# Whole key buffers, equal score halves, five query tiles, eight weight slots and new orders in a fused FFN and attention kernel

## The chip, the cores and the metric

The kernel runs on one core of a Trainium2 chip. The metric is the device time of one execution in microseconds (us). Beside it stands the span: the time from the first to the last instruction of the profiled execution. The engines are PE (TensorE, matmul), DVE (VectorE), ACT (ScalarE), POOL (GpSimd) and SP (SyncE, which issues all DMAs here).

## The reference, cut to what matters

```python
# x: 2 x 1024 x 512, float32; 16 query heads, 4 key heads, D = 128; HID = 1408
xn = layernorm(x)
qkv = einsum('bsh,oh->bso', xn, w_qkv)              # q, k, v = split(qkv)
q, k = layernorm(q) * g + b, layernorm(k) * g + b    # over D, each with its own g and b
q, k = rope(q), rope(k)
scores = einsum('bhqd,bhkd->bhqk', q, k) / sqrt(128) # causal; four query heads share a key head
s = einsum('bsd,od->bso', softmax(scores) @ v, w_o)
gate, up = silu(qlinear(xn, wq_gate)), qlinear(xn, wq_up)     # int32 weights less 128, scaled
g = silu(qlinear(gate * up, wq_down))
out = x + s * g
```

All products are float32: each operand is split into a high and a low part in PE's rounded float32, and three products (high-high, high-low, low-high) are added up in PSUM. The FFN drops the products with the low part of its weights if the kernel finds at run time that all of them are zero.

## The kernel before

**The FFN stage** comes first. The 16 token tiles of 128 rows form four groups of four. Each group runs over 11 chunks c of 128 hidden columns: gate and up products (`hidden`, L542), silu on ACT (L342), the product of both on DVE (L457), its high part on ACT (L349), its low part on POOL (L220), and the down product (`down`, L557) of the chunk before. The 33 weight tiles stand in `WEIGHTS` in the order gate 0, up 0, gate 1, up 1, down 0, gate 2, up 2, down 1, gate 3 and so on, numbered 0 to 32. Each is loaded once by SP (`load_raw`, L244) into one of four raw slots, becomes a high part on ACT (`high_of_weight`, L309) and a low part on DVE (`low_of_weight`, L413), and stays. A slot is free for tile r when the low part of tile r-4 is made. Even tiles' low parts are OR-ed on DVE (L425) and odd ones squared on ACT (L317) to find out whether any is not zero. SP's order at the start is: four tiles of x, raw tiles 0 to 3, the scales, tiles 4 to 7, 8 and 9, x tile 4, tiles 10 to 12, the store of the first group's transposed x (2 MB, L256), then tile 13 and on. ACT's order around it is: silu(0), high parts 6 and 7, high part of h(0), squares 1, 3, 5 and 7, high parts 8 to 12, squares 9 and 11, high parts 13 and 14, silu(1). From chunk 6 on, the attention weights pass through the same raw slots (`high_of_staged`, L325; L430), become two parts in two `stage` buffers and are stored in DRAM (L251).

The up part of chunk 2 is the sixth product in three PSUM banks `gu`, so it waits for silu(1), which reads the third.

**The attention stage** makes eight passes `it` (two batches of four key heads). A pass has eight token tiles n and these steps. `qkv` n: projection of tile n on PE (L1360, L1361, 24 matmuls), copies on ACT (L1176, L1179), low part of v on DVE (L1239). `stats`, `nbias`, `norm`, `scale`, `shift`, `rope`: layernorm and rotation by way of DVE (L1246 to L1251), POOL (L1132, L1135), DVE (L1259), ACT (L1186), DVE (L1265, L1266), POOL (L1142, L1143, L1151) and DVE (L1272 to L1278). `turn` n: transposes on PE (L1368), high parts on ACT (L1197, L1198), low parts on DVE (L1283, L1284). `S` u.h: scores of query tile u, head h, against (u+1)*128 keys (L1378), the minimum on DVE (L1297), exp on ACT (L1205). `sums`, `row`, `spread`: the sums' inverse on POOL (L1159), by DMA to DRAM and back to all partitions as `lb` (L1084, L1091). `T` u.j: transposes of weights (L1391), high part on ACT (L1217), low part on DVE (L1304). `PV` u.j (L1402). `a` u: scaling on DVE (L1311), parts on ACT (L1224) and POOL (L1165). `out` u: the output product (L1417) and its sum on DVE (L1322), and in the last pass of a batch the gate and x (L1326, L1328) and the store.

Each engine follows an order written out by hand, as a table of words such as `S4.2>` (the step for the next pass). `PE_OPENING` and its like hold the first two passes, `PE_PERIOD` passes 2 to 5 with their overlaps, `PE_CLOSING` the last. The steps S, qkv and turn take turns on the two slots of `s_ps`: a step waits until the one two before it has been read. Keys of tiles 0 to 3 have two buffers (`k_low`), of tiles 4 to 7 one (`k_high`), so ACT's `turn` of tiles 4 to 7 waits for the last score of the pass before. Queries have a ring of six tiles. The scores of tile 4 are products of 512 and of 128 columns in two banks:

```python
for part in range(u // HALF + 1):
    c1 = min(cols(u) - part * HALF * P, HALF * P)
    for n, (qp, kp) in enumerate(((0, 0), (0, 1), (1, 0))):
        keys = k_high[:, kp, 0:c1] if part else k_low[:, it % 2, kp, 0:c1]
```

Of the kernel before, what the change touches and what calls it, by code (L numbers as in the profile page):

```python
# [29 lines left out]
P = 128  # L30
# [49 lines left out]
def ffn_stage(nc, semaphores, dram, scratch):  # L80
# [4 lines left out]
    RAW_RING, STAGE_RING, X_RING, H_RING, GU_RING = 4, 2, 2, 2, 3  # L85

    ctx = ExitStack()
    with ctx:
# [43 lines left out]
        raw_in = [sem(f"raw_in{i}") for i in range(RAW_RING)]  # L132
# [40 lines left out]

        def raw_tile(r):
            return raw[:, r % RAW_RING, :].rearrange("p (c n) -> p c n", c=KC)
# [56 lines left out]
        def sp_program(sp, beside_last):  # L232
            def load_x(k):
                if k >= TPG + X_RING:
                    sp.wait_ge(turned, k - X_RING + 1)
                sp.dma_start(x_tile(k), x[k]).then_inc(x_semaphore(k), 16)

            def load_raw(r):
                if r >= RAW_RING:
                    sp.wait_ge(lo_done, r - RAW_RING + 1)  # L240
                dst = raw[:, r % RAW_RING, :]
                if r < len(WEIGHTS):
                    kind, c = WEIGHTS[r]
# [21 lines left out]
            for r in weights_in(-1)[:RAW_RING]:  # L265
                load_raw(r)
# [4 lines left out]
            for r in weights_in(-1)[RAW_RING:]:  # L271
                load_raw(r)
# [31 lines left out]
        def act_program(act):  # L304
            def high_of_weight(i):
                if i == 0:
                    act.wait_ge(consts_zero, 5)
                act.wait_ge(raw_in[i % RAW_RING], 16 * (i // RAW_RING + 1))
# [290 lines left out]
Q_RING = 6  # L599
# [52 lines left out]
qkv0 qkv1 qkv2 qkv3 qkv4 turn0 S0.0 S0.1 turn1 S0.2 S0.3 S1.0 S1.1 S1.2 T0.0 S1.3 qkv5 T1.0 T1.1 turn2 qkv6 S2.0  # L652
PV0.0 S2.1 turn3 S2.2 S2.3 S3.0 S3.1 T2.0 T2.1 S3.2 S3.3 PV1.0 qkv7 PV1.1 turn4 T2.2 out0 S4.0 PV2.0 S4.1 T3.0
T3.1 turn5 PV2.1 out1 S4.2 PV2.2 T3.2 T3.3 S4.3 PV3.0 S5.0 S5.1 PV3.1 T4.0 T4.1 S5.2 PV3.2 PV3.3 S5.3 out2 turn6
T4.2 PV4.0 PV4.1 T4.3 T4.4 PV4.2 S6.0 S6.1 T5.0 T5.1 PV4.3 S6.2 PV4.4 out3 PV5.0 T5.2 T5.3 turn7 S6.3 PV5.1
PV5.2 PV5.3 T5.4 T5.5 S7.0 S7.1 PV5.4 T6.0 PV5.5 S7.2 T6.1 T6.2 S7.3 qkv0> qkv1> T6.3 T6.4 PV6.0 qkv2> PV6.1
qkv3> out4 PV6.2 T6.5 T6.6 turn0> PV6.3 out5 S0.0> S0.1> PV6.4 S0.2> T7.0 turn1> PV6.5 PV6.6 T7.1 T7.2 S0.3>
S1.0> PV7.0 T7.3 PV7.1 T7.4 S1.1> T7.5 S1.2> PV7.2 PV7.3 S1.3> turn2> T7.6 PV7.4 qkv4> S2.0> T7.7 T0.0> PV7.5
S2.1> qkv5> PV7.6 S2.2> PV7.7 S2.3> out6 PV0.0> T1.0> T1.1> turn3> qkv6> S3.0> PV1.0> T2.0> T2.1> S3.1> S3.2>
# [191 lines left out]
def attention_stage(nc, semaphores, ffn, dram, scratch, out):  # L851
# [5 lines left out]
    with ctx:  # L857
# [649 lines left out]
```

## Time and profile before

| what | value |
|---|---|
| median of 3 runs | 1345.33 us (1344.91 to 1350.14) |
| the profiled execution | 1348.42 us |
| its span | 1346.6 us |
| PE, DVE, ACT, POOL busy | 97%, 74%, 57%, 42% of the span |
| mean granted clock of PE | 0.992 |

Busy time is what the profile records; matmuls are pipelined, so the time of one matmul in a row is longer than the distance to the next. A row of the chain of waits says what ended last at that time: the work itself or a transfer. "7.00 <-ACT hf L342" behind a row means that the engine was idle 7.00 us before it and what ended that.

### The profile page before, as it was taken

The numbers are of one execution on the slowest core, as the hardware profiler recorded it, in microseconds if no ns is written. First come the engines' busy times: TensorE is split into PE (matmuls) and PEld (weight loads), VectorE is DVE, ScalarE is ACT, GpSimd is POOL, SyncE is SP. The second block draws the span as 40 slices with busy tenths as digits, with TensorE's granted clock in tenths as the row PEclk, the third lists the DMA queues.
The fourth block names the chain that finished last, engine by engine and source line by source line (L and its number), as shares of the span: only waits on it lengthen the run. The fifth ranks groups of instructions, "written<-read, shape, count | busy, mean of one in ns | idle before, by whom it ended". The sixth has DMA issues, their size and how long they took to land.

```text
span 1346.6 us, 21116 instructions
## 1 busy us (share of the span) xinstructions
PE 1304.7 (97%) x6982; PEld 1106.3 (82%) x6982; DVE 994.4 (74%) x2475; ACT 773.2 (57%) x1668; POOL 562.1 (42%) x601
## 2 busy tenths in 40 slices
PE   6899999998999999999999999999999999999998
PEld 5677888877888888888888888888888888888876
DVE  6844453227987886878788989897887778687996
ACT  5734343226665566566566655665575657565762
POOL 1222222226535463544445535544554545345432
PEclk9899999998999999999999999999999999999999
DMA  6639676230251271136113733452144126203332
GB/s 199 210 139 329 253 285 228 82 98 23 72 142 56 64 200 59 25 87 197 45 33 98 226 95 104 133 148 64 48 135 117 48 64 183 77 9 79 118 94 94
DMA packets 117454, 160.15 MB, mean 119 GB/s; under 512 B 18528, under 2 KB 68192, under 8 KB 116832
## 3 DMA queue, kind: packets, MB, share of 16 engines
q1 hardware_dynamic: 117344, 158.77, 39.2%
q8 instruction: 58, 0.95, 0.3%
q14 instruction: 52, 0.43, 0.1%
HBM read 120.86 MB, written 37.88 MB: 118 GB/s over the span
## 4 chain that ended last, share of the span: by engine, by line
PE 87%; DVE 6%; issue 2%; DMA 2%; ACT 1%; POOL 1%; SPq 0%; ACTq 0%; DVEq 0%; POOLq 0%
PE s_ps L1378 14%; PE a_ps L1402 13%; PE y_ps L1417 13%; PE s_ps L1360 13%; PE gu L542 12%; PE t_ps L1391 9%; PE s_ps L1361 6%; PE y L557 5%; PE s_ps L1368 2%; DVE pT L1304 1%; DVE pbuf L1297 1%; DMA raw<-in_wg 1%; DMA wqkvT_scratch<-stage 1%; DVE yacc L1326 1%; DMA xt<-xT_scratch 0%
## 5 line engine op out<-in xcount | busy, mean ns | idle before, releaser
L1217 ACT CAST pT<-t_ps 128x512 fp32r<-128x512 f32 x288 | 164.8, 587 | 149.2 <-PE t_ps L1391 119.7
L1360 PE MATMUL s_ps<-wT,xt 128*128 128x512 f32 x672 | 238.8, 396 | 0.3 <-DMA xt<-xT_scratch 0.3
L1304 DVE TENSOR_TENSOR pT<-t_ps,pT 128x512 fp32r<-128x512 f32 x288 | 195.2, 685 | 41.7 <-ACT pT L1217 40.1
L1297 DVE CUSTOM_DVE_ANT_0 pbuf<-s_ps,hide 128x128 f32<-128x128 f32 (+7 forms) x256 | 191.4, 750 | 37.6 <-PE s_ps L1378 34.9
L1205 ACT ACTIVATE pbuf<-pbuf,least 128x128 f32<-128x128 f32 (+7 forms) x256 | 199.2, 782 | 6.7 <-DVE least L1297 6.7
L1378 PE MATMUL s_ps<-k_low,q 128*128 128x512 f32 (+3 forms) x768 | 195.2, 369 | 6.9 <-DVE k_low L1284 3.3
L1417 PE MATMUL y_ps<-woT,aT 128*128 128x512 f32 x768 | 187.8, 393 | 1.2 <-DVE yacc L1322 0.9
L1361 PE MATMUL s_ps<-wT,xt 128*128 128x256 f32 x672 | 188.0, 280 | 0.0
L1402 PE MATMUL a_ps<-pT,v_low 128*128 128x512 f32 x624 | 176.6, 403 | 0.5 <-DVE pT L1304 0.5
L1417 PEld LDWEIGHTS y_ps<-woT,aT 128*128 128x128 f32 x768 | 141.6, 188 | 31.2 <-issue 1.9
L1391 PE MATMUL t_ps<-ident,pbuf 128*128 128x128 f32 x1152 | 156.3, 274 | 5.7 <-DVE pT L1304 5.6
L1378 PEld LDWEIGHTS s_ps<-k_low,q 128*128 128x128 f32 x768 | 131.1, 192 | 29.7 <-DVE k_low L1284 4.5
L1391 PEld LDWEIGHTS t_ps<-ident,pbuf 128*128 128x128 f32 x1152 | 133.4, 141 | 23.8 <-DVE pT L1304 6.1
L1360 PEld LDWEIGHTS s_ps<-wT,xt 128*128 128x128 f32 x672 | 126.2, 188 | 27.5 <-DVE least L1297 0.5
L1165 POOL TENSOR_TENSOR aT<-lb,aT 128x512 fp32r<-128x512 f32 x64 | 103.5, 1618 | 91.1 <-ACT aT L1224 90.7
L1142 POOL TENSOR_TENSOR heads<-heads,rows 128x512 f32<-128x512 f32 x61 | 79.3, 1300 | 146.0 <-DVE heads L1266 145.9
L220 POOL TENSOR_TENSOR hT<-hf,hT 128x512 fp32r<-128x512 f32 x44 | 59.6, 1355 | 190.1 <-ACT hT L349 190.1
L1186 ACT ACTIVATE heads<-heads,nbias,rstd 128x128 f32<-128x128 f32 x305 | 124.2, 486 | 16.9 <-DVE nbias L1259 16.9
L1159 POOL TENSOR_TENSOR linv<-lsum,minus_one 128x4 f32<-128x4 f32 x64 | 72.4, 1131 | 141.3 <-ACT pbuf L1205 140.5
L1361 PEld LDWEIGHTS s_ps<-wT,xt 128*128 128x128 f32 x672 | 126.5, 188 | 0.7
L1402 PEld LDWEIGHTS a_ps<-pT,v_low 128*128 128x128 f32 x624 | 109.8, 189 | 19.8 <-DVE pT L1304 1.3
L1151 POOL TENSOR_TENSOR rotated<-heads,sin_sb 128x320 f32<-128x320 f32 x122 | 106.2, 893 | 21.8 <-DVE heads L1278 17.6
(129 smaller groups left out, 2216.2 us busy)
## 6 DMA issues: line engine op xcount, KB each, us to landing
xt<-xT_scratch SPq DMA_DIRECT2D x56, 512.0 KB, 4.2
wT<-wqkvT_scratch SPq DMA_DIRECT2D x48, 512.0 KB, 7.4
woT<-woT_scratch SPq DMA_DIRECT2D x32, 512.0 KB, 6.1
lb<-l_scratch SPq DMA_DIRECT2D x64, 256.0 KB, 4.5
wqkvT_scratch<-stage SPq DMA_DIRECT2D x24, 512.0 KB, 3.3
xT_scratch<-xT SPq DMA_DIRECT2D x4, 2048.0 KB, 7.1
woT_scratch<-stage SPq DMA_DIRECT2D x16, 512.0 KB, 2.9
raw<-in_wqkv SPq DMA_DIRECT2D x24, 256.0 KB, 4.1
```

What stands on the lines that cost most here:

```text
L542: last = pe.matmul(out, w[:, c, wp, k, :], xT[:, g % 2, :, xp, k, :], start=at == 0, stop=at == len(products) - 1)
L1186: last = act.activation(y, y, ACT.Identity, bias=nbias[:, n % 2, h:h + 1], scale=rstd[:, n % 2, h:h + 1])
L1205: act.activation(weights(it, u, h), weights(it, u, h), ACT.Exp, bias=least[:, n % SUM_RING, h:h + 1], scale=-1.0, accum_out=lsum[:, n % SU ...
L1217: act.copy(pT[:, k % PT_RING, 0, :], t_ps[:, k % 2, :]).then_inc(pthi_done, 1)
L1297: dve.tensor_tensor_reduce(weights(it, u, h), s_ps[:, slot, 0:cols(u)], hide[:, NST * P - cols(u):], 1.0, HIDDEN, ALU.add, ALU.min, accum_ ...
L1304: dve.tensor_tensor(pT[:, k % PT_RING, 1, :], t_ps[:, k % 2, :], pT[:, k % PT_RING, 0, :], ALU.subtract).then_inc(ptlo_done, 1)
L1360: pe.matmul(s_ps[:, slot, 0:REP * D], lhs, wT[:, wp, c, 0:REP * D], start=first, stop=final)
L1361: last = pe.matmul(s_ps[:, slot, REP * D:KV_COLS], lhs, wT[:, wp, c, REP * D:], start=first, stop=final)
L1378: last = pe.matmul(s_ps[:, slot, part * 512:part * 512 + c1], q_place(it, u, qp)[:, h, :], keys, start=n == 0, stop=n == 2)
L1391: last = pe.transpose(t_ps[:, k % 2, h * P:(h + 1) * P], weights(it, u, h)[:, j * P:(j + 1) * P], ident[:, :])
L1402: last = pe.matmul(a_ps[:, :], v_place(it, j, vp), pT[:, k % PT_RING, pp, :], start=j == 0 and n == 0, stop=j == u and n == 2)
L1417: last = pe.matmul(y_ps[:, :], aT[:, ap, h, i % A_RING, :], woT[:, wp, h, :], start=at == 0, stop=at == len(products) - 1)
```

## The change

- FFN: eight slots for the weight tiles. Slots 4 to 7 are the halves of the two `stage` buffers, which stay unused until the weights are done. A tile waits for the low part of the tile eight before it, and SP issues tiles 0 to 7 ahead of the scales. The staged attention tiles keep four slots; the first two wait for the last weight's low part. x tiles 4 and 5 wait for the transpose of tile 0 and 1.
- Keys of all eight tiles have two buffers (`keys`); ACT's wait for the last score of the pass before is gone. The query ring has five tiles. `v_high` and `v_low` change places in SBUF.
- The scores of query tiles 4 to 7 are made in two equal pieces, each in its bank; DVE's minimum reads both in one instruction.
- New tables for the opening and the closing on all five engines; the period's tables stay.

```diff
+    WEIGHT_RING = RAW_RING + 2 * STAGE_RING
+            return r % WEIGHT_RING if r < len(WEIGHTS) else (r - len(WEIGHTS)) % RAW_RING
+            if slot >= RAW_RING:
+                return stage[:, (slot - RAW_RING) // 2, (slot - RAW_RING) % 2].bitcast(F32)
-                if k >= TPG + X_RING:
-                    sp.wait_ge(turned, k - X_RING + 1)
+                if k >= TPG:
+                    sp.wait_ge(turned, k - (X_RING if k >= TPG + X_RING else TPG) + 1)
-                if r >= RAW_RING:
-                    sp.wait_ge(lo_done, r - RAW_RING + 1)
+                if raw_before(r) is not None:
+                    sp.wait_ge(lo_done, raw_before(r) + 1)
-            for r in weights_in(-1)[:RAW_RING]:
+            for r in weights_in(-1):
                 load_raw(r)
+                if j < STAGE_RING:
+                    act.wait_ge(lo_done, len(WEIGHTS))
-Q_RING = 6
+Q_RING = 5
-qkv0 qkv1 qkv2 qkv3 qkv4 turn0 S0.0 S0.1 turn1 S0.2 S0.3 S1.0 S1.1 S1.2 T0.0 S1.3 qkv5 T1.0 T1.1 turn2 qkv6 S2.0
-PV0.0 S2.1 turn3 S2.2 S2.3 S3.0 S3.1 T2.0 T2.1 S3.2 S3.3 PV1.0 qkv7 PV1.1 turn4 T2.2 out0 S4.0 PV2.0 S4.1 T3.0
+qkv0 qkv1 qkv2 qkv3 turn0 S0.0 S0.1 S0.2 S0.3 turn1 qkv4 T0.0 S1.0 S1.1 S1.2 S1.3 turn2 qkv5 S2.0 T1.0 PV0.0
+S2.1 qkv6 PV1.0 S2.2 T1.1 turn3 S2.3 out0 S3.0 S3.1 PV1.1 T2.0 S3.2 qkv7 PV2.0 S3.3 T2.1 T2.2 turn4 out1 S4.0
...
-PV5.2 PV5.3 T5.4 T5.5 S7.0 S7.1 PV5.4 T6.0 PV5.5 S7.2 T6.1 T6.2 S7.3 qkv0> qkv1> T6.3 T6.4 PV6.0 qkv2> PV6.1
+PV5.2 PV5.3 PV5.4 qkv0> T6.0 T6.1 qkv1> PV5.5 out3 T6.2 turn7 T6.3 qkv2> S7.0 PV6.0 T6.4 qkv3> S7.1 PV6.1 S7.2
...
-PV7.0 PV7.1 PV7.2 T7.4 T7.5 out5 T7.6 T7.7 PV7.3 PV7.4 PV7.5 PV7.6 PV7.7 out6 out7
+T7.1 T7.2 PV7.0 T7.3 T7.4 PV7.1 PV7.2 T7.5 PV7.3 T7.6 PV7.4 T7.7 PV7.5 PV7.6 PV7.7 out6 out7
...
-qkv0 stats0 qkv1 nbias0 stats1 scale0 stats2 nbias1 qkv2 rope0 scale1 qkv3 stats3 nbias2 turn0 qkv4 rope1 S0.0
+qkv0 stats0 nbias0 stats1 scale0 nbias1 qkv1 stats2 qkv2 rope0 scale1 nbias2 qkv3 turn0 S0.0 scale2 S0.1 rope1
+S0.2 S0.3 stats3 turn1 rope2 nbias3 qkv4 S1.0 S1.1 S1.2 S1.3 T0.0 stats4 turn2 scale3 S2.0 qkv5 nbias4 a0 stats5
...
-spread4 row5 load2 spread5 store1 row6 spread6 load3 store2 load4 store3 row7 spread7 load5 store4 load6 store5
+spread4 load2 row5 store1 spread5 load3 row6 store2 store3 load4 load5 spread6 store4 row7 spread7 store5 load6
...
+        keys = sb("keys", [P, 2, 2, S], F32R)
+        def pieces(u):
+            return 1 if u < HALF else 2
+        def scores(slot, u):
+            if pieces(u) > 1 and u < UNITS - 1:
+                return s_ps[:, slot, :].rearrange("p (b n) -> p b n", b=2)[:, :, 0:cols(u) // 2]
+            return s_ps[:, slot, 0:cols(u)]
-                    if n >= HALF and it > 0:
-                        act.wait_ge(s_done, s_count(it - 1, UNITS - 1, REP - 1) + 1)
-                    dve.tensor_tensor_reduce(weights(it, u, h), s_ps[:, slot, 0:cols(u)], hide[:, NST * P - cols(u):],
+                    dve.tensor_tensor_reduce(in_pieces(weights(it, u, h), u), scores(slot, u), in_pieces(hide[:, NST * P - cols(u):], u),
-                    for part in range(u // HALF + 1):
-                        c1 = min(cols(u) - part * HALF * P, HALF * P)
+                    width = cols(u) // pieces(u)
+                    for part in range(pieces(u)):
+                                             keys[:, it % 2, kp, part * width:(part + 1) * width],
```

## Rows read from the trace of the kernel before

**Rows 1.** The page: busy time, share of the span, instructions.

```profile
PE 1304.7 (97%) x6982; PEld 1106.3 (82%) x6982; DVE 994.4 (74%) x2475; ACT 773.2 (57%) x1668; POOL 562.1 (42%) x601
```

**Rows 2.** Table by stage: stretch, length, busy PE, PEld, DVE, ACT, POOL, clock, DMA share, rate.

```profile
314.00:332.00 18.00, 13.48 (x68) 12.03 (x66) 13.65 (x60) 14.40 (x42) 11.99 (x15) 0.72 0.01 1
332.00:346.00 14.00, 12.86 (x76) 10.77 (x75) 13.06 (x44) 5.80 (x16) 9.83 (x11) 1.00 0.47 132
...
430.00:460.00 30.00, 28.82 (x172) 23.88 (x171) 26.42 (x77) 16.54 (x42) 15.68 (x18) 1.00 0.24 54
...
486.00:527.00 41.00, 41.00 (x235) 35.67 (x235) 32.53 (x80) 25.32 (x54) 17.20 (x19) 1.00 0.53 152
...
557.00:685.00 128.00, 127.81 (x728) 110.67 (x727) 101.77 (x278) 80.51 (x181) 61.19 (x65) 1.00 0.33 91
```

**Rows 3.** Chain of waits, 14 to 60 us: start, us, what.

```profile
25.50 0.72 ACT gbuf L317 x2
26.23 0.62 ACT wgT L309
...
29.54 8.85 DMA raw<-in_wg
...
39.13 0.58 ACT hf L342
```

**Rows 4.** Timeline of the FFN's start: start, us, engine, line, operation, count, idle before.

```profile
16.37 0.68 DVE L413 SCALAR_TENSOR_TENSOR wgT<-raw,wgT 128x512 fp32r<-128x512 int32 x1
...
23.12 0.33 SPq L244 DMA_DIRECT2D raw<-in_wd  x1
...
27.97 0.43 SPq L256 DMA_DIRECT2D xT_scratch<-xT  x1
...
39.76 5.49 PE L542 MATMUL gu<-xT,wuT 128*128 128x512 f32 x12 [7.00 <-ACT hf L342]
...
41.97 1.47 POOL L220 TENSOR_TENSOR hT<-hf,hT 128x512 fp32r<-128x512 f32 x1 [11.44 <-ACT hT L349]
...
45.47 2.98 PE L557 MATMUL y<-wdT,hT 128*128 128x512 f32 x12
```

**Rows 5.** Timeline of PE, pass 1: heads of query tiles 4, 5 and 6.

```profile
492.03 0.85 PE L1378 MATMUL s_ps<-k_low,q 128*128 128x512 f32 x3
492.72 0.44 PE L1378 MATMUL s_ps<-k_high,q 128*128 128x128 f32 x3
493.00 1.06 PE L1391 MATMUL t_ps<-ident,pbuf 128*128 128x128 f32 x8
...
495.63 0.85 PE L1378 MATMUL s_ps<-k_low,q 128*128 128x512 f32 x3
...
496.68 0.85 PE L1402 MATMUL a_ps<-pT,v_low 128*128 128x512 f32 x3
...
513.30 0.85 PE L1378 MATMUL s_ps<-k_low,q 128*128 128x512 f32 x3
...
514.53 0.86 PE L1402 MATMUL a_ps<-pT,v_low 128*128 128x512 f32 x3
```

**Rows 6.** Timeline of the start of attention, pass 0.

```profile
311.63 1.71 POOL L1151 TENSOR_TENSOR rotated<-heads,sin_sb 128x320 f32<-128x320 f32 x2
...
312.56 2.04 ACT L1186 ACTIVATE heads<-heads,nbias,rstd 128x128 f32<-128x128 f32 x5 [2.12 <-DVE nbias L1259]
...
314.64 0.49 DVE L1278 TENSOR_TENSOR heads<-heads,rotated 128x320 f32<-128x320 f32 x1
...
317.69 0.71 PE L1368 MATMUL s_ps<-ident,heads 128*128 128x128 f32 x5
...
330.14 0.63 PE L1360 MATMUL s_ps<-wT,xT 128*128 128x512 f32 x1
```

**Rows 7.** Groups of DVE by line and shape: count, busy us, mean ns, idle before.

```profile
L1297 DVE CUSTOM_DVE_ANT_0 pbuf<-s_ps,hide 128x640 f32<-128x640 f32 x32 | 26.1, 815 | 0.6 <-PE s_ps L1378 0.6
...
L1272 DVE TENSOR_TENSOR yacc<-yacc,cos_sb 128x640 f32<-128x640 f32 x3 | 2.5, 819 | 0.0
```

More of the change, by code:

```diff
@@ L131, in ffn_stage @@
         scales_in = sem("scales_in")
-        raw_in = [sem(f"raw_in{i}") for i in range(RAW_RING)]
+        raw_in = [sem(f"raw_in{i}") for i in range(WEIGHT_RING)]
         x_in = [sem(f"x_in{i}") for i in range(TPG)]
@@ L172, in weight_place, with raw_slot, raw_uses, raw_before @@
             return (wgT if kind == "g" else wuT)[:, c, part]
+        def raw_slot(r):
+            return r % WEIGHT_RING if r < len(WEIGHTS) else (r - len(WEIGHTS)) % RAW_RING
+        def raw_uses(r):
+            return sum(raw_slot(q) == raw_slot(r) for q in range(r + 1))
+        def raw_before(r):
+            return max((q for q in range(r) if raw_slot(q) == raw_slot(r)), default=None)
         def raw_tile(r):
-            return raw[:, r % RAW_RING, :].rearrange("p (c n) -> p c n", c=KC)
+            slot = raw_slot(r)
+            if slot >= RAW_RING:
+                return stage[:, (slot - RAW_RING) // 2, (slot - RAW_RING) % 2].bitcast(F32)
+            return raw[:, slot, :].rearrange("p (c n) -> p c n", c=KC)
         def x_tile(k):
@@ L1000, in cols, with in_pieces @@
             return (u + 1) * P
+        def pieces(u):
+            return 1 if u < HALF else 2
+        def in_pieces(ap, u):
+            return ap.rearrange("p (b n) -> p b n", b=pieces(u)) if pieces(u) > 1 and u < UNITS - 1 else ap
+        def scores(slot, u):
+            if pieces(u) > 1 and u < UNITS - 1:
+                return s_ps[:, slot, :].rearrange("p (b n) -> p b n", b=2)[:, :, 0:cols(u) // 2]
+            return s_ps[:, slot, 0:cols(u)]
         def weights(it, u, h):
@@ L1011, in k_place @@
         def k_place(it, n, part):
-            if n < HALF:
-                return k_low[:, it % 2, part, n * P:(n + 1) * P]
-            return k_high[:, part, (n - HALF) * P:(n - HALF + 1) * P]
+            return keys[:, it % 2, part, n * P:(n + 1) * P]
         def v_place(it, n, part):
@@ L1373, in pe_program @@
                         pe.wait_ge(qklo_done, tile_count(it, u) + 1)
-                    for part in range(u // HALF + 1):
-                        c1 = min(cols(u) - part * HALF * P, HALF * P)
+                    width = cols(u) // pieces(u)
+                    for part in range(pieces(u)):
                         for n, (qp, kp) in enumerate(((0, 0), (0, 1), (1, 0))):
-                            keys = k_high[:, kp, 0:c1] if part else k_low[:, it % 2, kp, 0:c1]
-                            last = pe.matmul(s_ps[:, slot, part * 512:part * 512 + c1], q_place(it, u, qp)[:, h, :], keys,
+                            last = pe.matmul(s_ps[:, slot, part * 512:part * 512 + width], q_place(it, u, qp)[:, h, :],
+                                             keys[:, it % 2, kp, part * width:(part + 1) * width],
                                              start=n == 0, stop=n == 2)
```

143 lines of the change are left out of this document (69 added, 74 removed).

## The prediction, made before the result was known

> **What bounds the kernel now.** I read the page's engine line first: PE is busy 97% of the span, DVE 74%, ACT 57% [rows 1]. Then the table by stage. In a steady pass over one key head, PE is busy 127.81 of 128 us, DVE about 102 [rows 2]; so in passes 1 to 6 only PE's own work can be made shorter. The places where PE isn't full are the ends: the first 45 us of the FFN, the start of attention (314 to 346 us: 26.3 of 32 us busy, and a granted clock of 0.72 in the first part, a mean of 2.4 and 1.2 GHz), the turn from pass 0 to pass 1 (430 to 460: 28.8 of 30), and the last pass [rows 2]. The chain of waits tells what ends last in the first of these: DMA raw<-in_wg, 8.85 us, then ACT, then PE [rows 3]. The reader should see two different kinds of gain here: fewer PE nanoseconds where PE is full, and holes filled where it isn't.
>
> **The change part by part. 1, eight slots for FFN weights.** The hole before: the up part of chunk 2 begins on PE at 39.76 after 7.00 us of idling, so it could have begun at 32.8 [rows 4]; it needs the PSUM bank that silu(1) on ACT empties, and silu(1) (39.13 [rows 3]) stands on ACT behind the high parts of weight tiles 13 and 14 (down 3, gate 5). With four slots tile 13 is asked for after tile 9's low part, so SP issues the 2 MB store of xT at 27.97 and tiles 13 and 14 after it; the load of 14, issued at 29.54, takes 8.85 us [rows 3, 4]. With eight slots tile r waits for the low part of r-8. Tiles 4 to 7 go out at once, 8 and 9 when they used to be 4 and 5, tiles 10 to 12 behind the low parts of 2 to 4; the last of these, one before tile 5's at 16.37, ends at 16.4, and the store is issued behind it at about 17, 11 us earlier. Tile 13 waits for tile 5's low part (16.37 + 0.68 = 17.1) and lands, 8.85 us behind the store, by 26; tile 14 is issued at about 23.1, the time at which tile 10 goes now [rows 4].
> What is late next is ACT itself: its fourth square of low parts starts at 25.50 and its next step at 26.23 [rows 3]. Then come the high parts of tiles 8 to 12 (five of 0.62 us) to 29.3, squares of 9 and 11 (0.8 with their issue) to 30.9, high parts 13 and 14 to 32.2, silu(1) 0.7 to 32.9. So the up part starts near 33.0, no later than PE is free by more than 0.2. The next down product needs the low part of h from POOL: DVE has three low parts and two ORs of bits, 0.7 us each, before its product (about 34.9), ACT's high part 0.6, POOL 1.47 [rows 4]: 37.2. It started at 45.47 [rows 4]. Gain 45.5 - 37.2 = **8.3 us**; this holds the slow products too (5.49 us for twelve after the hole, 2.98 for the next twelve [rows 4]). Bounds: 6.5 (the hole alone, less what ACT is late again), 9.2 (the hole and the slow products, 6.8 + 2.5, if POOL's step is hidden). After this the FFN is bound by PE, so the 8.3 us stay. The new waits cost nothing: on SP, x tile 4 (ahead of tiles 10 to 12 and the store) waits for the first transpose, over by 11; on ACT, the first staged high part (ahead of silu and all that follows) waits for the last weight's low part, which stands more than a chunk before it in DVE's order. The scales are issued behind four more loads (1 MB, 4 us at the rate of that stretch) and are needed at 19. If that cover were gone, silu(0) would move by the lateness.
>
> **2, equal halves.** A head's scores are three products a piece. For query tile 4 (640 keys) 512 and 128 columns become 320 and 320; tile 5 512+256 becomes 384+384; tile 6 512+384 becomes 448+448; tile 7 stays. From the start of a head to the start of what follows: tile 6 1.23 us, tile 5 1.05 [rows 5], so 128 columns more cost 0.18, and tile 4 should cost 0.87. It costs 0.97 in the row shown and up to 1.07 (four heads, mean 1.02); its three 128-column products alone take 0.28 against 0.69 for three of 512, four times the columns [rows 5]. Something other than columns sets their pace, and a half of 320 (0.145 by the line) lies above it, so 0.15 a head, 32 heads, **5.0 us**, bounds 3.2 and 6.4. Tiles 5 and 6 gain nothing: the sum of columns and the number of weight loads are the same. As PE is full, it comes off the span at once.
> Rule against row: the Trainium skill, TensorE: Matmul & The Clock Gate, section Back-to-back issue gap, gives an isolated warm product N/2.4 + 2.5 ns, so 216 + 56 for 512 and 128 and twice 136 for 320: no gain. The sum by it would be 5.0 smaller. The rows above disagree, 0.28 us for three of 128 being some 93 ns each.
> DVE's minimum then reads two pieces in one instruction. Before, 640 in one run take 815 ns; an operation of 640 that is broken up (the rope product on yacc) takes 819 [rows 7]. Cost 0; bounds 0 and twice the time, see the rivals.
>
> **3, keys whole, five query tiles, moved buffers.** What goes is ACT's wait, for key tiles 4 to 7, on the last score of the pass before. In the order that score stands half a pass earlier, so nothing; nor can it cost. Query slot k is now free after tile k-5: also long over in every order. The move of v_low changes addresses. 0.
>
> **4, new orders for passes 0 and 7 (passes 2 to 5 keep theirs).** Start of attention. Before, PE did five projections, turned tile 0 at 317.69 and began projection 5 at 330.14 [rows 6]. After, turn 0 stands before projection 4. DVE's rope of tile 0 ended at 314.64 + 0.48 [rows 6], so turn 0 moves to about 315 and the first scores to 317.5; but DVE has scale 2 and rope 1 between these scores, and rope 1 waits for ACT's norm (2.04), DVE's scale and POOL's shift, whose second half alone takes 1.71 [rows 6]. I walk this to turn 1 at 322, where it was, projection 4 until 329 (half of it at the low clock), the scores of tile 1 to 332, projection 5 at 332.6. That is 2.5 us behind, with turn 2 (0.55) done. Behind this the new order has PV0, PV1 and out0 between the scores, where the old one idles 1.1 us of 332 to 346 [rows 2] and 0.6 behind it, and I get S3.1 some 0.9 us ahead. **1 us**. Bounds: all idle time and half of the slow stretch is +5; a second fall of the clock, -3.
> Turn to pass 1: projections of pass 1 now start before turn 7, so its chain over DVE and POOL begins earlier; 1.2 us of idle PE are there [rows 2]: **1 us**, 0 to 1.2. Last pass: scores finish earlier, blocks of PV later, the last output's chain is the same. SP has wo, loads, rows and stores in new places: store 4 is ahead of row 7, and row 7 to lb takes about 6.6 us against some 14 us of PE work behind the last score. I take 0, -3 to +3, about half of what this pass has in holes.
>
> **Sum.** 8.3 + 5.0 + 1 + 1 = 15.3 us. The profiled execution took 1348.4 us (span 1346.6, 1.8 around it), so 1333.1 for it. The median of the runs is 1345.3, 3.1 less; by that **1330.0**.
>
> **The rivals.**
> (a) The halves give nothing: if the slow 128-column products only hide a start-up that the next product pays anyway, the 5.0 goes: 1335.0. For it: the matmul's ends are modelled. Against it: the head of 640 takes nearly as long as that of 768, start to start [rows 5]. The page's rule above would have the same result. 0.12.
> (b) The store of xT still catches the loads: it now leaves at 17 with tiles 13 to 15 behind it, and if it is slower beside the loads of tiles 8 to 12 and x, ACT waits as before and the change doesn't do what it says there: 8.3 lost, 1338.3. For it: 8.85 us for one load behind that store [rows 3]. Against: tile 13 has 5 us of margin. 0.12.
> (c) The new orders take more than they give: pass 0 and pass 7 lose 3 each: 1338. 0.1.
> (d) Slower: DVE's minimum in two pieces. Place: scores of tiles 4 to 6, twelve instructions of 0.82 to 1.09 us a pass. From 486 to 527 PE is full and DVE is busy 32.5 of 41 us [rows 2]: 8.5 us free, so it decides from 0.7 us more an instruction. At twice the time DVE has 11.4 more, 2.9 over: eight passes 23 us, less 15.3: 1353. Against it: the broken-up 640 at 819 ns [rows 7]. 0.05.
>
> **How the numbers follow.** Forecast 0.55 (own range 1322 to 1336), (a) 0.12, (b) 0.12, (c) 0.1, (d) 0.05, the rest unnamed. The ends: all bounds good give 9.2 + 6.4 + 5 + 1.2 + 3, but hardly together; 1320 to 1341 leaves out (d) and the tails. A measurement of this kernel tells about 0.5%, 6.7 us, from no change, so "faster" ends at 1338.6: forecast, (a), most of (b), half of (c): 0.77. Same 0.15, slower 0.08.
>
> **What would show it.** Right: no PE hole over 1 us between 14 and 60 us, the first staged wait some 8 us earlier; heads of query tile 4 at 0.87 us; PE's busy time 5 us less; rows of 320, 384 and 448 columns. Wrong: silu(1) behind DMA raw again, a DVE minimum over 0.9 us at 640, a granted clock under 0.72 from 314 to 332, PE waiting on lb or xg in the last 25 us.

## The result, and the profile after

The changed kernel takes 1340.5 us (median of ten executions, 1335.8 to 1341.6), the kernel before beside it 1346.7: ratio 0.9947, 95% interval 0.9935 to 0.9960. Six more executions of it, in e9 below, gave 1338.6, ratio 0.9938 (0.9924 to 0.9952). The sign was right; the gain, 6 to 9 us, is about half of the 15.3 that the sum has. The profiled execution took 1340.15 (span 1338.4), 8.3 less than the profiled one of before.

To see where the time went, I cut the span at starts of products on TensorE's timeline: the first gate product, the first down products of chunks 0 and 1, the up products behind the judgement, the first qkv product of attention, and the first output products of passes 1 and 6. Two further profiles of the experiments below stand beside it: the changed kernel once more, and the same with all old orders.

| stretch, us | before | changed | changed again | with old orders |
|---|---|---|---|---|
| first gate product to first down product | 13.00 | 13.42 | 11.28 | 12.99 |
| to the down product of chunk 1 (the slots) | 18.40 | 9.80 | 9.81 | 9.81 |
| over the judgement, to the up products at 90.10 (before) | 44.63 | 47.00 | 45.04 | 44.56 |
| to the first qkv product | 206.66 | 206.63 | 206.47 | 207.57 |
| opening: to the first output product of pass 1 | 202.09 | 203.94 | 203.42 | 200.79 |
| passes 1 to 5 (pass 4 by itself) | 641.81 (128.76) | 638.57 (128.32) | 638.61 (128.36) | 637.40 (127.03) |
| from pass 6 to the end | 205.97 | 204.97 | 204.93 | 204.83 |

**The slots.** TensorE's timeline at the start of the FFN (start, us, engine, line, operation, count, idle before); the up product of chunk 2 and the down product answer to [rows 4]:

```profile
14.02 5.20 PE L558 MATMUL gu<-xT,wgT 128*128 128x512 f32 x12 [0.77 <-ACT xT L349]
...
27.44 2.91 PE L573 MATMUL y<-wdT,hT 128*128 128x512 f32 x12
...
33.10 3.06 PE L558 MATMUL gu<-xT,wuT 128*128 128x512 f32 x12
...
37.25 3.02 PE L573 MATMUL y<-wdT,hT 128*128 128x512 f32 x12 [0.65 <-POOL hT L236]
```

The 7.00 us hole is gone, and the two starts are where the sum put them (33.0 and 37.2). Of the changed kernel profiled again:

```profile
13.87 3.04 PE L558 MATMUL gu<-xT,wgT 128*128 128x512 f32 x12 [0.78 <-ACT xT L349]
```

The same twelve products took 5.20 us in one execution and 3.04 in the other: 427 ns from start to start against 233. In the changed kernel 427 ns is also what such a product takes at 70 to 73 us, where the granted clock is 0.50, that is 1.2 GHz; so the slow ones ran at the lower level, although the profile notes 1.00 there. That is 2.1 us between two executions of one kernel, and a reason why they spread over 5 us. Of the 14 profiles of this document, four (e1, e4, e6, e9) have the quick kind.

**The judgement.** TensorE before, in the changed kernel, then in its second profile:

```profile
76.61 2.10 PE L542 MATMUL gu<-xT,wgT 128*128 128x512 f32 x8 [2.44 <-issue]
```

```profile
64.03 0.38 PE L585 MATMUL prep<-any_low,ones 128*128 128x1 f32 x2 [1.03 <-DVE any_low L465]
...
69.19 3.10 PE L558 MATMUL gu<-xT,wgT 128*128 128x512 f32 x8 [1.93 <-issue]
```

```profile
61.74 0.38 PE L585 MATMUL prep<-any_low,ones 128*128 128x1 f32 x2 [1.03 <-DVE any_low L465]
...
66.51 2.10 PE L558 MATMUL gu<-xT,wgT 128*128 128x512 f32 x8 [1.52 <-issue]
```

TensorE now reaches the judgement before VectorE has it, waits, and stands idle again behind it, where the branch is. After that the eight gate products took 3.10 us in one execution and 2.10 in the other; the granted clock was 0.86 at 64 to 76 us in the first, a mean of 2.4 and 1.2 GHz, and 1.00 at 62 to 72 in the second. Ahead of that TensorE had idled twice, 1.0 and 1.9 us in the one, 1.0 and 1.5 in the other. So 2.4 us of the gain were gone here in the profile of the result, 0.4 in the second. The clock is what parts the profiles: this stretch takes 44.4 to 45.0 us in the eight (before, and seven with eight slots) whose clock stayed at 2.4 GHz, and 45.9 to 47.7 in the six (five with eight slots, and e2 with four) whose clock fell to 1.2 GHz at the branch. The length of the idle time alone doesn't part them: before idled 2.44 us there and kept its clock, e10 idled 0.4 and 1.9 and lost it.

**The opening, the halves.** By stage (stretch, length, then busy PE, PEld, DVE, ACT, POOL, granted clock, DMA share, rate), the kernel before, then the changed one:

```profile
346.00:390.00 44.00, 44.00 (x247) 37.45 (x247) 39.74 (x87) 32.31 (x71) 22.76 (x24) 1.00 0.26 61
```

```profile
340.00:384.00 44.00, 40.05 (x229) 34.36 (x228) 42.53 (x94) 28.01 (x64) 22.01 (x22) 1.00 0.25 67
...
424.00:454.00 30.00, 30.00 (x181) 26.21 (x180) 23.96 (x65) 21.23 (x50) 13.77 (x16) 1.00 0.24 42
```

The turn to pass 1 is full (28.8 of 30 in [rows 2]). But at 340 to 384 TensorE idles 4 us, and VectorE is busy 42.5 of 44 (39.7 before). Two heads of query tile 4 and what follows, which answer to [rows 5]:

```profile
488.24 1.05 PE L1402 MATMUL s_ps<-keys,q 128*128 128x320 f32 x6
489.13 1.04 PE L1416 MATMUL t_ps<-ident,pbuf 128*128 128x128 f32 x8
489.92 1.13 PE L1402 MATMUL s_ps<-keys,q 128*128 128x320 f32 x6
490.89 0.86 PE L1427 MATMUL a_ps<-pT,v_low 128*128 128x512 f32 x3
```

From the head's start to the next step's they take 0.89 and 0.97 us, where [rows 5] has 0.97 for the better kind.

### The profile page after: what moved, and what is told of

Its sections match the earlier page's. It is cut to its first block, busy times and chain, and to the rows that moved or that the text cites. A ratio compares the mean times of both kernels' runs of the same rounds, so it can differ in the third digit from the quotient of the medians.

```text
span 1338.4 us, 21119 instructions
## 1 busy us (share of the span) xinstructions
PE 1297.1 (97%) x6982; PEld 1109.5 (83%) x6982; DVE 997.4 (75%) x2475; ACT 769.7 (58%) x1668; POOL 566.2 (42%) x601
## 4 chain that ended last, share of the span: by engine, by line
PE 84%; DVE 9%; issue 3%; ACT 2%; POOL 1%; DMA 1%; SPq 0%; DVEq 0%; ACTq 0%; POOLq 0%
PE s_ps L1402 13%; PE a_ps L1427 13%; PE s_ps L1385 12%; PE y_ps L1442 12%; PE gu L558 10%; PE t_ps L1416 8%; PE s_ps L1386 6%; PE y L573 5%; PE s_ps L1393 2%; DVE pT L1329 1%; DVE pbuf L1322 1%; DMA wqkvT_scratch<-stage 1%; DVE lb L1336 0%; DVE gbuf L441 0%; DVE yacc L1351 0%
## 5 line engine op out<-in xcount | busy, mean ns | idle before, releaser
L1402 PE MATMUL s_ps<-keys,q 128*128 128x384 f32 (+5 forms) x1152 | 249.1, 347 | 7.4 <-DVE keys L1309 3.6
L1402 PEld LDWEIGHTS s_ps<-keys,q 128*128 128x128 f32 x1152 | 194.7, 189 | 32.9 <-DVE least L1322 5.3
L1427 PE MATMUL a_ps<-pT,v_low 128*128 128x512 f32 x624 | 173.9, 399 | 0.3 <-DVE lb L1336 0.3
L1192 POOL TENSOR_TENSOR aT<-lb,aT 128x512 fp32r<-128x512 f32 x64 | 105.4, 1648 | 62.2 <-ACT aT L1249 62.0
```

Source lines behind the costliest of these rows:

```text
L1402: last = pe.matmul(s_ps[:, slot, part * 512:part * 512 + width], q_place(it, u, qp)[:, h, :], keys[:, it % 2, kp, part * width:(part + 1) ...
L1427: last = pe.matmul(a_ps[:, :], v_place(it, j, vp), pT[:, k % PT_RING, pp, :], start=j == 0 and n == 0, stop=j == u and n == 2)
```

## Experiments: each part alone

**e1, the kernel before with the eight slots alone** (the changed FFN and staging code, the old attention).

> The kernel before with the eight weight slots alone; keys, scores and orders as before. Theory (the FFN's start gives 8.2 us and the judgement of the weights' low parts takes 2.3 back, the rest of the gain is elsewhere): first projection of attention at 290.9 in place of 296.8, and 5.9 us off the time, 1340.8 against 1346.7. Rival (the two holes about the judgement belong to that one profiled execution): 8.3 us off, 1338.4. Rival (attention gives the gain back, since its loads of weights and x come at fixed times): under 3 us off.

Measured: 1338.7 us (1337.0 to 1341.7), before 1347.7, ratio 0.9936 (0.9923 to 0.9949): 9.0 less. The slots alone are worth as much as the whole change or more. From the first down product to that of chunk 1 it takes 9.81 us, as the changed kernel; the judgement's stretch is 45.04. The first rival holds: the 2.4 us lost there belong to single executions.

**e2, the kernel before with whole keys, five query tiles and equal halves**, old orders, old slots.

> The kernel before with whole keys, five query tiles and equal halves; four weight slots and all orders as before. Theory (the halves give 0.65 us in every pass, and the new orders cost something): heads of query tile 4 at 0.87 us, 5.2 us off, 1341.5 against 1346.7. Rival (a) of the prediction, halves give nothing: 1346.7. Rival (the new orders were needed to turn shorter scores into time, passes 0 and 7 of the old ones keep their holes): 3.5 us off, 1343.

Measured: 1343.2 us (1342.0 to 1344.9), ratio 0.9964 (0.9951 to 0.9977): 4.5 less. By stretches it gains 0.96 in the opening, 3.17 in passes 1 to 5 and 1.08 at the end, 5.2 in all, with the same granted clock over the first 45 us of attention as before (0.89): rival (a) falls. Its judgement stretch is 45.94, 1.3 longer than before with the FFN untouched, behind a fall of the clock: that loss needs no slots.

**e3, the changed kernel with the pieces uneven again.**

```diff
-width = cols(u) // pieces(u)
+at = part * 512
+width = min(cols(u) - at, 512)
```

> The kernel after with its pieces uneven again (512 and the rest), all else as after. Theory (halves 0.65 us a pass): 5.2 us slower than after, 1345.7; 128-column products of tile 4 are back, heads at 1.02 us. Rival (the time after is set by DVE where it matters): as after, 1340.5.

Measured: 1342.9 us (1339.6 to 1347.4), ratio 0.9959 (0.9944 to 0.9973): 2.4 above the changed kernel by the medians, between the two numbers and under half of the theory's 5.2; against e9 it is 4.3. In the profiles it is 2.3 more in the opening (206.24), 2.7 over passes 1 to 5 (641.28) and 2.2 at the end (207.20). But the execution profiled is its slowest: TensorE's clock fell twice more in its opening than in the changed kernel's, and once in its last pass, where e8 lost 1.5 us by the like. The 2.7 us without a fall fit e2; the rest can't be told from the clock.

**e4, the changed kernel with the judgement ahead of the x statistics on VectorE.**

```diff
+if s == JUDGED - 1:
+    judge()
 for k in tiles_turned(s + 2):
     stats_of(k)
 lows(weights[:2], staged[:1])
 for k in tiles_turned(s + 2):
     moments_of(k)
-if s == JUDGED - 1:
-    judge()
```

> The kernel after; in chunk 5 of the FFN, DVE makes the judgement of the weights' low parts ahead of the statistics of an x tile, not behind them. Theory (DVE is late for the judgement, PE waits 1.2 us for it, and this hole with the one of the branch behind it brings the low clock): the first hole shrinks to about 0.3, the products behind the branch run at the full clock, 2.3 us off after: 1338.2. Rival (the clock falls for the branch's hole alone): 0.9 off, 1339.6. Rival (hidden by a later wait): 1340.5.

Measured: 1338.7 us (1338.0 to 1340.3), ratio 0.9934 (0.9921 to 0.9946): 1.8 below the changed kernel, as the first theory had it. The intervals of the two overlap, though, the unchanged kernel gave 1338.6 in e9, and e7 shows no gain of this kind: the hole behind the branch grew to 2.67 us, the clock fell there all the same (0.86 at 63 to 75 us), and the first twelve products of this execution happened to be the quick kind.

Slots and halves add up to 13.5, which leaves the new orders with a loss of 5 to 7, where the forecast had a gain of 2.

## Experiments: the orders

**e5, e6 and e10: the changed kernel with all ten tables of orders taken back, with those of the closing alone, and with those of the opening alone.** Each replaces the tables of five engines, and nothing else.

> The changed kernel with all five engines' written-out orders of the opening and the closing taken back to those of before; the eight slots, whole keys, five query tiles and halves stay. The profiles of the runs so far split the time from the first qkv product to the end in three: to the first output product of pass 1 (before 202.09, changed 203.94, halves with old orders 201.13 us), on to that of pass 6 (641.81, 638.57, 638.64), and to the end (205.97, 204.97, 204.89). Theory one (slots and halves add, and the new opening takes 2.8 to 4.2 of it): the differences of the two single edits add, 9.0 + 4.5 = 13.5 below the kernel before, 6 to 7 below the changed kernel; in the profile 201.1 to the first output product of pass 1. Theory two (the slots hand over at another moment, and the gains do not add whatever the orders): as the changed kernel, 6 to 7 below before, and the first stretch 203 or more.

> The changed kernel with the closing's five orders taken back, the opening's new ones kept. Theory one (the loss of the new orders is in the opening alone): as the changed kernel, 6 to 7 us below before; first stretch 203.9 to 205.4, last stretch 204.9. Rival (the closing carries it): near the run with both orders taken back, 13 below before. If both carry half: 10 below.

> The changed kernel with the opening's five orders taken back, the closing's new ones kept. Theory (the opening alone carries the loss of the new orders): as the run with all old orders, 12 to 13 us below before; first stretch 200.7, last stretch 204.9. Rival (the closing carries a part, in pass 4 or in the last stretch): 9 to 10 below before, with pass 4 at 128.3 in place of 127.05 and the last stretch over 205.5.

**e9, the changed kernel again**, on the chip of e10 and e11.

> The changed kernel once more, beside the next two and on their chip. It gives the spread that its profile shows by itself: 6 to 7 us below before; from the first qkv product to the first output product of pass 1 203.7 to 205.4 us, pass 4 128.3 us (127.05 in the three runs with the closing's old orders and the slots), and, if the first products after the judgement run at 2.4 GHz this time, up to 2 us less ahead of the first qkv product than its profile shows (290.88).

| kernel | median, us | ratio, 95% | opening | pass 4 | end |
|---|---|---|---|---|---|
| e5, all old orders | 1334.4 | 0.9905 (0.9892 to 0.9918) | 200.79 | 127.03 | 204.83 |
| e10, old opening, new closing | 1336.4 | 0.9920 (0.9907 to 0.9933) | 201.36 | 128.36 | 204.94 |
| e6, new opening, old closing | 1337.3 | 0.9934 (0.9921 to 0.9947) | 203.72 | 127.05 | 204.89 |
| e9, all new | 1338.6 | 0.9938 (0.9924 to 0.9952) | 203.42 | 128.36 | 204.93 |

e9 came out 8.7 below before, beyond the 6 to 7 expected; its first products and those behind the judgement were the quick kind. By the times alone only e5 is clear of e9; the intervals of e6 and e10 overlap e9's. e5 is the version that beats both: 12.4 us below before, close to the 13.3 of the sum's first two terms. Theory one holds for e5. The new opening costs 2 to 3.3 us: 203.4 to 203.9 (205.4 in e4) against 200.7 (e7) to 201.4. TensorE's clock at the start of attention isn't the reason: over the first 45 us it was granted 0.92 in the changed kernel and in e5, with 203.94 and 200.79. By the times e6 (9.4 below before, 6 to 7 expected) and e10 (10.9, 12 to 13 expected) seem to say that both tables carried a part; by the stretches it is the opening. The new closing costs 0.1 to 0.3 us at the end, as long as the clock stays up. But it opens a hole of 1.8 us on TensorE in pass 7, where the old one has 0.6, and in two of the eight profiles with it (e3, e8) the clock fell right behind; none of the six with the old closing has that. In the same way, in five of the eight profiles with the new opening (e3, e4, e6, e9, e12) the clock fell once more behind the hole ahead of turn 4 (below); with the old opening never. The other difference, 1.3 us in pass 4, seemed to go with the closing; e12 (below) has the new closing and 127.01 there, and e2 the old one and 128.40, so it does not. Its place shows in the timelines of e10, then of e5:

```profile
872.28 1.72 POOL L1178 TENSOR_TENSOR rotated<-heads,sin_sb 128x320 f32<-128x320 f32 x2
873.96 2.00 POOL L1192 TENSOR_TENSOR aT<-lb,aT 128x512 fp32r<-128x512 f32 x1
...
873.12 1.43 DVE L1351 TENSOR_TENSOR yacc<-yacc,xg 128x512 f32<-128x512 f32 x1
874.58 1.93 DVE L1353 TENSOR_TENSOR xg<-yacc,xg 128x512 f32<-128x512 f32 x1
...
878.03 1.32 PE L1402 MATMUL s_ps<-keys,q 128*128 128x384 f32 x6 [0.57 <-DVE least L1322]
```

```profile
871.65 2.26 POOL L1178 TENSOR_TENSOR rotated<-heads,sin_sb 128x320 f32<-128x320 f32 x2
...
872.48 0.69 DVE L1351 TENSOR_TENSOR yacc<-yacc,xg 128x512 f32<-128x512 f32 x1
873.21 1.25 DVE L1353 TENSOR_TENSOR xg<-yacc,xg 128x512 f32<-128x512 f32 x1
...
876.68 1.21 PE L1402 MATMUL s_ps<-keys,q 128*128 128x384 f32 x6
```

The engines' orders are the same in both. In e5 VectorE's sum goes through in 0.69 us and GpSimd's rotation takes 2.26; in e10 GpSimd takes 1.72 and VectorE 1.43, then 1.93 beside the next GpSimd operation, and TensorE waits for the scores' minimum behind it. One of the two engines waits for the other, and the order in which they arrive decides which. All 14 profiles agree: VectorE's sum takes 0.69 us in the four with 127.0 us in pass 4, and 1.41 to 1.44 in the ten with 128.3 or more.

**e7, e5 with the judgement early.**

> As the run with all old orders, and VectorE's judgement of the counted part put ahead of the x statistics of the same chunk. Theory (TensorE's wait of 1.2 us for any_low, 0.6 in the run with slots alone, is paid by the end): 0.6 to 1.8 below the run with all old orders, 14 to 15 below before; no wait for any_low in the profile. Rival (the wait lies beside the loading of the branch's code, which then shows as 2.6 to 2.8 us of idle time in place of 2.1 to 2.2): the same as with all old orders within 0.5.

Measured: 1335.0 us (1331.2 to 1336.9), ratio 0.9908 (0.9893 to 0.9922): no gain over e5. It is as the rival had it, though the idle time grew less than the rival's 2.6 to 2.8:

```profile
65.32 0.28 PE L585 MATMUL prep<-any_low,ones 128*128 128x1 f32 x2
...
70.91 2.63 PE L558 MATMUL gu<-xT,wgT 128*128 128x512 f32 x8 [2.42 <-issue]
```

TensorE no longer waits for any_low, and is idle 2.42 us behind the branch in place of 1.5 to 1.9. By start-to-start times the two idle spells together are 2.6 us here, 2.4 in e5, 2.6 before. Its judgement stretch, 47.69, holds two falls of the clock (0.79 at 36 to 44 us, 0.72 at 70 to 76) and tells nothing of the order. The same profile lost 1.8 us elsewhere, in code that e5 and the changed kernel share. GpSimd's step for chunk 1, here and then in the changed kernel, the latter with VectorE's operation beside it:

```profile
34.93 3.26 POOL L236 TENSOR_TENSOR hT<-hf,hT 128x512 fp32r<-128x512 f32 x1 [4.84 <-ACT hT L365]
```

```profile
35.74 1.45 POOL L236 TENSOR_TENSOR hT<-hf,hT 128x512 fp32r<-128x512 f32 x1 [4.84 <-ACT hT L365]
...
35.98 1.76 DVE L429 SCALAR_TENSOR_TENSOR wdT<-raw,wdT 128x512 fp32r<-128x512 int32 x1
```

Either VectorE's 0.69 us operation takes 1.76, or GpSimd's 1.45 takes 3.26; the down product waits for the latter.

## Experiments: what the new opening costs, and why

The first 45 us of attention and the next 45, in e5 and then in the changed kernel:

```profile
289.54:334.54 45.00, 39.66 (x225) 34.88 (x225) 33.16 (x132) 26.74 (x69) 26.87 (x32) 0.92 0.15 48
334.54:379.54 45.00, 43.77 (x245) 37.78 (x245) 40.81 (x101) 32.70 (x73) 21.96 (x24) 1.00 0.23 61
```

```profile
290.88:335.88 45.00, 37.05 (x205) 32.03 (x206) 30.34 (x116) 24.42 (x64) 22.99 (x27) 0.92 0.19 59
335.88:380.88 45.00, 41.05 (x232) 35.13 (x232) 44.40 (x105) 29.17 (x67) 25.39 (x26) 1.00 0.23 67
```

TensorE idles 2.6 us more in the first and 2.7 more in the second; behind them e5 idles 1.2 us up to the end of the opening, the changed kernel not at all.

The largest hole of the new opening is 2.64 us ahead of turn 4. GpSimd, VectorE and TensorE of the changed kernel:

```profile
349.69 2.17 POOL L1178 TENSOR_TENSOR rotated<-yacc,sin_sb 128x320 f32<-128x320 f32 x2
352.56 2.08 POOL L1192 TENSOR_TENSOR aT<-lb,aT 128x512 fp32r<-128x512 f32 x1 [0.70 <-ACT aT L1249]
354.62 1.30 POOL L1169 TENSOR_TENSOR yacc<-yacc,rows 128x512 f32<-128x512 f32 x1
...
350.08 1.04 DVE L1290 TENSOR_TENSOR yacc<-yacc,rows 128x512 f32<-128x512 f32 x1
351.05 0.97 DVE L1291 TENSOR_TENSOR yacc<-yacc,rows 128x128 f32<-128x128 f32 x1
...
353.14 1.66 DVE L1291 TENSOR_TENSOR yacc<-yacc,rows 128x128 f32<-128x128 f32 x1
354.73 1.88 DVE L1297 TENSOR_TENSOR yacc<-yacc,cos_sb 128x640 f32<-128x640 f32 x1
...
357.93 0.77 PE L1393 MATMUL s_ps<-ident,yacc 128*128 128x128 f32 x5 [2.64 <-DVE v_high L1264]
```

Over the whole trace the 128x128 scaling takes 0.28 us in the 48 cases with no GpSimd operation beside it, and 1.63 to 1.67 in the six that began while GpSimd was at the low part of the attention output (L1192); each of these six ends 0.15 us behind GpSimd's operation. VectorE's operations that read a score or a product from PSUM don't change: the minimum over 640 takes 0.81 either way. The Trainium skill, SBUF — State Buffer, section Who interferes with whom, has the rule: a VectorE operation with two SBUF inputs and a GpSimd one that reads SBUF exclude each other, and the later one waits until the first is over. The rows agree, in both directions. They differ in one thing: beside GpSimd's 1.2 us power of a 128x5 tile (L1162) VectorE's 128x512 scaling keeps its 0.69 us (0.68 to 0.73) in all eleven cases.

Counted over the opening, the scalings, rotations and biases that are lengthened so are 11, with 8.5 us too much between them, under the old order (before, e1, e2, e5, e7, e10), and 17 with 11.4 to 11.8 under the new (changed, e3, e4, e6, e9, e12). The 3 us more are about what the new opening loses, but that they are its cause is argued and not shown: in e11 (below) they are 0.9 us less, 17 with 10.7, and the opening is no shorter; in e8 they are 1.0 less, 18 with 10.6, and it is 0.9 to 1.4 shorter. Three experiments try the holes singly.

**e8: VectorE's scaling of tile 6 behind the rotation of tile 4, GpSimd's low part a1 behind the shift of tile 5.** (The expectation calls a1 on GpSimd the scaling by the sums.)

```diff
 DVE:  ... S3.2 scale5 out0
-scale6 rope4 qkv7 S3.3 stats7
+rope4 qkv7 S3.3 scale6 stats7
 POOL: ... sums2 shift4
-a1 shift5 sums3
+shift5 a1 sums3
```

> The changed kernel with one step of two orders of the opening turned round: on VectorE the scaling of tile 6 goes behind the rotation of tile 4 and the eviction of qkv7, and on GpSimd the scaling by the sums (a1) goes behind the shift of tile 5. Theory one (the 2.80 us hole at 355.0 is VectorE's scale5, scale6 and rope4 lengthened beside GpSimd's a1 and shift5, 2.01, 2.34 and 2.98 us where the same take 0.97, 0.97 and 1.8 alone): the hole ahead of turn4 falls under 0.8 us and the kernel is 2 us below the changed one. Theory two (VectorE is full from 340 to 384, 42.5 of 44 us, so that what is moved is late a few us on): the hole is spread over later waits and the kernel is within 0.5 of the changed one, that is 6 to 7 below before.

Measured: 1338.8 us (1334.8 to 1340.3), ratio 0.9938 (0.9924 to 0.9952), 1.7 below the changed kernel and equal to e9. The opening takes 202.50, 0.9 less than e9's and 1.4 less than the first profile's; but its last stretch takes 206.48 in place of 204.9, with the clock fallen in pass 7, and that takes the gain back in this profile. TensorE in the opening, then the stretch of pass 7:

```profile
353.17 0.76 PE L1393 MATMUL s_ps<-ident,yacc 128*128 128x128 f32 x5
353.69 2.09 PE L1442 MATMUL y_ps<-woT,aT 128*128 128x512 f32 x8
356.81 1.19 PE L1442 MATMUL y_ps<-woT,aT 128*128 128x512 f32 x4 [1.02 <-POOL aT L1192]
```

```profile
1193.00:1203.00 10.00, 8.15 (x42) 7.00 (x41) 8.13 (x22) 4.95 (x13) 3.24 (x4) 0.83 0.09 13
```

The hole is gone; 1.0 us of it came back at once as a wait for the moved GpSimd step. So the truth lies between the two theories: the hole was of those rows, and about half of it returned. By the times alone no gain is shown.

**e11: VectorE's eviction of qkv1 ahead of the statistics of tile 1**, as in the old order.

```diff
-qkv0 stats0 nbias0 stats1 scale0 nbias1 qkv1 stats2
+qkv0 stats0 qkv1 nbias0 stats1 scale0 nbias1 stats2
```

> The changed kernel with one step of VectorE's opening turned round: the eviction of qkv1 goes ahead of nbias0, stats1, scale0 and nbias1, as in the order of before. Theory one (the wait of 2.09 us ahead of qkv3 is paid by the end): it is gone and the kernel is 1.5 to 2 us below the changed one. Theory two (turn0 and with it the first scores hang on the chain norm, scale, shift and rotation of tile 0 and not on TensorE, so that TensorE only waits later): the wait of 2.24 us ahead of S0.0 grows by as much, and the kernel stays within 0.5 of the changed one.

**e12: projection 4 ahead of turn 0 again**, on the three engines that carry it.

```diff
-qkv3 turn0 S0.0 S0.1 S0.2 S0.3 turn1 qkv4 T0.0
+qkv3 qkv4 turn0 S0.0 S0.1 S0.2 S0.3 turn1 T0.0
```

> The changed kernel with projection 4 put back ahead of turn 0 on TensorE, ScalarE and VectorE, where it stood before; the rest of the new opening stays. The step tried is the forecast's walk: turn 0 before projection 4 was to bring the first scores forward. In the changed kernel TensorE waits 2.24 us ahead of the first score and 2.5 to 2.7 us ahead of turn 1, with 4.2 us of projection work standing behind both. Theory one (projection 4 was the cover of that chain, and taking it away cost the time): with it back the wait ahead of the first score falls under 0.5 us, the stretch from the first qkv product to the first output product of pass 1 falls from 203.4 to 205.4 to 201.5 to 202.5 us, and the kernel is about 2 us below the changed one, 8.5 below before. Theory two (the chain of tiles 0 and 1 over GpSimd and VectorE sets the pace, and the cover only moves the idle time behind turn 1): the stretch stays at 203 or more, and the kernel within 0.7 us of the changed one.

Measured: e11 1339.8 us (1335.3 to 1343.2), ratio 0.9946 (0.9930 to 0.9963), opening 203.50; e12 1342.3 us (1337.7 to 1344.1), ratio 0.9960 (0.9946 to 0.9975), opening 207.40. In e11 theory two held: ratio and opening are those of the changed kernel. In e12 neither theory did: the stretch is over 203, as theory two had it, but 3.5 to 4 us longer than the changed kernel's, and the kernel is 1.8 above the changed one (3.7 above e9), not within 0.7. TensorE in the changed kernel, in e11 and in e12, and e12's first 45 us of attention:

```profile
305.56 0.50 PE L1385 MATMUL s_ps<-wT,xT 128*128 128x512 f32 x1 [1.93 <-DVE v_low L1264]
...
312.62 0.85 PE L1402 MATMUL s_ps<-keys,q 128*128 128x128 f32 x6 [2.08 <-DVE keys L1309]
...
317.79 1.33 PE L1393 MATMUL s_ps<-ident,heads 128*128 128x128 f32 x5 [2.55 <-DVE least L1322]
```

```profile
307.11 0.74 PE L1393 MATMUL s_ps<-ident,heads 128*128 128x128 f32 x5 [1.60 <-DVE heads L1303]
309.71 2.31 PE L1402 MATMUL s_ps<-keys,q 128*128 128x128 f32 x9 [1.86 <-DVE keys L1309]
...
315.40 1.33 PE L1393 MATMUL s_ps<-ident,heads 128*128 128x128 f32 x5 [2.19 <-DVE least L1322]
```

```profile
319.58 1.33 PE L1393 MATMUL s_ps<-ident,heads 128*128 128x128 f32 x5 [2.18 <-DVE least L1322]
324.80 1.09 PE L1416 MATMUL t_ps<-ident,pbuf 128*128 128x128 f32 x4 [3.89 <-ACT pbuf L1230]
```

```profile
288.51:333.51 45.00, 34.49 (x186) 29.94 (x187) 27.58 (x109) 22.39 (x58) 20.12 (x24) 0.85 0.16 53
```

In e11 the wait ahead of projection 3 becomes one ahead of turn 0. In e12 projection 4 covers nothing where it is put, and leaves 3.89 us bare behind turn 1; and with more idle time TensorE's granted clock there is 0.85, where the changed kernel has 0.92. By these waits the chain of a tile over GpSimd, VectorE and ScalarE sets the pace at the start of the opening, and moving TensorE's work about only moves its idle time, or adds to it.

## Why the prediction was right in two terms and wrong in the third

**Slots, 8.3.** Right, by its own steps: 8.6 in the stretch, up 2 at 33.10 and down 1 at 37.25. The rival of the caught store (b) falls: the store left at 16.8, and no high part waits for a load. "After this the FFN is bound by PE, so the 8.3 us stay" was too short: some 30 us later TensorE meets VectorE's judgement before it is made. What that costs is little while the clock stays up (44.4 to 45.0 us with eight slots, 44.6 before); the 2.4 us lost in the result's profile are mostly the eight products at 1.2 GHz behind two idle spells, which the second profile doesn't have, and e2 lost 1.3 there without the slots.

**Halves, 5.0.** Right: 5.2 by e2's stretches, 4.5 by its times, though e3's times show only 2.4 to 4.3. (0.15 us in 32 heads is 4.8; and the 9.2 among the bounds of the slots is 9.3.) A head of tile 4 was to take 0.87 and takes 0.88 to 1.00, mean 0.93, where it took 1.02. So 0.09 of the 0.15 a head shows in the head itself. The rest shows in the step right behind it: from start to start a `PV` block there takes 0.75 us before and 0.76 in e3, 0.70 with halves, and a block of transposes 0.46, 0.46 and 0.44. The 128-column products held up what came next; rival (a) had supposed that they save it something. Rival (d) falls: the minimum over 640 takes 814 ns in two pieces, 815 before [rows 7].

**New orders, 1 + 1 + 0.** This step failed. The turn to pass 1 gained as said: the 1.2 us of idle time there are gone. The last pass gained nothing, as said, but its new hole of 1.8 us cost 1.5 us more in e8, where the clock fell. The walk through the start of attention did not hold. It had turn 1 at 25.2 us from the first qkv product, projection 5 at 35.8, 2.5 behind the old order, and S3.1 0.9 us ahead; behind that it counted no loss up to the turn. Measured, turn 1 starts at 26.9 and projection 5 at 37.7, 4.3 behind. The two orders have done different work by then, so I compare the starts less the usual time of all steps issued before them, an estimate from the distances in the traces. So counted, the new opening is still 0.7 to 2 us behind at projection 7 (changed, e6, e8, e9 and e11 against before, e2, e5, e7 and e10), where the walk had it ahead. Then, between projection 7 and turn 5, where the forecast counted nothing, it loses 4 us or so more (about 3 in e8), and the old one none: that is the hole ahead of turn 4 and the waits behind it. Some 3 us come back by the end, which leaves 2 to 3.3. The new order also filled VectorE there: 44.4 of 45 us, 40.8 in e5.

Two things were left out of the walk. VectorE's order puts the eviction of qkv1 behind the statistics of tile 1, and projection 3 waits 1.9 us for it; but e11 took that wait away without a gain, so it isn't what costs the time. And I walked the chain with durations of operations that stand alone, while the new order sets more of them beside GpSimd's: 17 lengthened in place of 11. The rows of the prediction show no such price, though the trace of before has eleven cases. e8 shows that this makes the hole ahead of turn 4; for the rest of the loss it stays argued. The bound of -3 was in the text, for a second fall of the clock: that did come, in five of eight profiles, but the changed kernel's own profile lost its time without it. Rival (c), which has the mechanism in its name, had pass 0 right (3) and its time, 1338, is near what came; pass 7, from which it took the other 3, lost nothing of that size, so its time is partly luck.

The profile of the result adds up: 8.6 (slots) + 5.2 (halves, by e2) - 2.8 (opening, 203.94 against e2's 201.13) - 2.4 (judgement) - 0.4 (first products) = 8.2 us, the difference of the spans. By its medians the kernel gained 6 to 9. What single executions add or take is some 2 us each at the first products and at the judgement, 1.3 in pass 4, and what the clock takes behind the new holes of the opening and the closing. How often each comes in executions without a profile isn't known.

## What to carry to other kernels

Try the parts of a change one by one: here two parts of three gave 12 us and the third took 4 to 6 back, and together they looked like a small success. Where VectorE is over 90% busy, price its operations on SBUF by their rows beside GpSimd, not by those that stand alone, and count how many the new order sets side by side. A wait filled by moving work of the engine that waits stays a wait, if the chain behind it lies on other engines. Follow a new order to the point at which both orders are the same again: here the walk ended ahead of the largest loss. And cut several profiles of one kernel at the same points of its work, with the granted clock of each stretch, before a difference of 2 us is put down to a change.

## What I had not expected of the hardware

The exclusion of VectorE and GpSimd has two outcomes in one and the same order: 0.69 and 2.26 us or 1.43 and 1.72, and a pass that is 1.3 us longer or not (127.0 in e5, e6, e7 and e12, 128.3 to 128.4 in the changed kernel, e2, e4, e8 to e11). The lengthening reaches 1.4 us for an operation of 0.28. That taking GpSimd's work away from the opening would give back the whole loss was not tried. And a hole of one size doesn't settle the clock: behind 2.64 us of idle time ahead of turn 4 it stayed at 2.4 GHz in the changed kernel's first profile (1.00 at 350 to 370 us), and behind 2.65 us in its second it fell to 1.2 (0.91 at 345 to 365).
